# Two key chunks' squares and norms placed ahead of the first query weights' split

## What was changed

On ScalarE the squares of chunks 0 and 1 move ahead of the high part of the first query weights. On VectorE the norms of both chunks move ahead of the low part of these weights, each directly behind its own mean of squares, and the rotation of chunk 1 moves ahead of the low part of the value weights. No instruction is added or removed, and the orders of TensorE, GpSimd and the DMA queues stay.

```diff
@@ ScalarE @@
             key_high()
-            query_high(0)
             square(0)
             square(1)
+            query_high(0)
             value_high()
             query_high(1)
             values_out(0)
@@ VectorE @@
             key_low()
             masks()
+            mean_squares(0)
+            chunk_norm(0)
+            mean_squares(1)
+            chunk_norm(1)
             query_low(0)
-            mean_squares(0)
-            mean_squares(1)
-            chunk_norm(0)
+            rope(1)
             value_low()
-            chunk_norm(1)
             query_low(1)
-            rope(1)
             mean_squares(2)
             query_high(2)
             query_high(3)
```

## The program it belongs to

```python
x = x + cross_attention0(layernorm(x), context, ...)   # here
x = x + factor_ffn(layernorm(x), ...)
x = x + latent_attention1(layernorm(x), context, ...)
x = x + gated_ffn1(layernorm(x), ...)

def cross_attention0(x, ctx, ...):
    q = rms_norm((x @ wq).reshape(B, L, 16, 128), q_norm_w)
    k = rms_norm((x @ wk).reshape(B, L, 4, 128), k_norm_w)
    v = (x @ wv).reshape(B, L, 4, 128)
    k_ctx = rms_norm((ctx @ wk_ctx).reshape(B, T, 4, 128), k_norm_w)
    v_ctx = (ctx @ wv_ctx).reshape(B, T, 4, 128)
    q, k = rotate(q), rotate(k)
    probs = softmax(q @ concat(k_ctx, k).T / sqrt(128) + causal_mask)
    return (probs @ concat(v_ctx, v)) @ wo
```

## Where the time went without the edit

| what | before |
|---|---|
| median of 3 runs | 177.31 us |
| profiled execution: its own time, span of the slowest core | 176.25 us, 174.4 us |
| PE busy | 151.3 us (87%) |
| DVE busy | 104.1 us (60%) |
| ACT busy | 98.7 us (57%) |
| POOL busy | 89.5 us (51%) |
| `chunk_rms` (L352, POOL), mean of 12 | 1178 ns |
| `chunk_norm` (L969, DVE), mean of 12 | 686 ns |
| `rope`'s first product (L978, DVE), mean of 10 | 926 ns |
| granted TensorE clock | full in all 40 slices |

### Its profile

One profiled execution on the slowest core, in us unless ns is written; L12 is line 12 of the kernel. 1 busy time (PEld: TensorE's weight loads), 2 busy tenths in 40 slices (PEclk: granted clock), 3 DMA queues, 4 the chain that ended last, 5 costly groups with the idle time before them and its releaser, 6 DMA issues. The chain is left out here.

```text
span 174.4 us, 3262 instructions; the slowest of 8 cores (173.0 to 174.4 us)
## 1 busy us (share of the span) xinstructions
PE 151.3 (87%) x1090; PEld 116.3 (67%) x1090; DVE 104.1 (60%) x230; ACT 98.7 (57%) x309; POOL 89.5 (51%) x96
## 2 busy tenths in 40 slices
PE   0484997897999999999989985998999989978993
PEld 0231573484987877999779754785877767665892
DVE  1642899998775775433507478259655522869660
ACT  2126982988689296666337584335763377336320
POOL 1242466675685969786408997459352650052000
PEclk9999999999999999999999999999999999999999
DMA  5999997029981321179844000000000000000000
GB/s 111 281 298 329 354 333 161 1 96 319 286 319 17 116 62 60 60 178 276 331 126 163 2 0 0 4 2 0 4 0 4 0 0 0 4 0 0 0 34 32
DMA packets 5616, 19.03 MB, mean 109 GB/s; under 512 B 1040, under 2 KB 1744, under 8 KB 4832
## 3 DMA queue, kind: packets, MB, share of 16 engines
q1 hardware_dynamic: 5456, 18.76, 34.3%
q10 hardware_dynamic: 144, 0.07, 0.1%
HBM read 18.56 MB, written 0.26 MB: 108 GB/s over the span
## 5 line engine op out<-in xcount | busy, mean ns | idle before, releaser
L373 POOL TENSOR_TENSOR prob<-prob,s_inv 128x512 f32<-128x512 f32 x16 | 17.0, 1065 | 21.2 <-DVE s_inv L1013 19.6
L352 POOL TENSOR_TENSOR rs<-ms,minus_half 128x4 f32<-128x4 f32 x12 | 14.1, 1178 | 10.7 <-DVE ms L946 10.2
L616 ACT ACTIVATE probT<-t_ps 128x512 f32<-128x512 f32 x16 | 9.5, 597 | 11.0 <-PE t_ps L1372 10.9
L360 POOL TENSOR_TENSOR qr<-qc,qs 128x512 f32<-128x512 f32 x10 | 12.7, 1270 | 5.3 <-DVE qs L980 5.3
L1398 PE MATMUL out_ps<-wo,att 128*128 128x256 f32 x64 | 15.2, 381 | 0.0
L567 ACT ACTIVATE sq<-q_ps 128x128 f32<-128x128 f32 x48 | 12.7, 289 | 4.2 <-PE q_ps L113 3.8
L1398 PEld LDWEIGHTS out_ps<-wo,att 128*128 128x128 f32 x64 | 11.5, 190 | 1.6 <-issue 0.4
L603 ACT ACTIVATE prob<-s_ps,s_bias 128x128 f32<-128x128 f32 x32 | 11.3, 376 | 2.2 <-DVE s_bias L988 2.1
L397 POOL TENSOR_TENSOR qf<-qc,qs 128x256 f32<-128x256 f32 x8 | 6.0, 752 | 10.8 <-DVE qs L1071 10.8
L1372 PE MATMUL t_ps<-ident,prob 128*128 128x128 f32 x64 | 9.9, 277 | 1.9 <-POOL prob L373 1.9
L978 DVE TENSOR_TENSOR qc<-qn,cos_w 128x512 f32<-128x512 f32 x10 | 9.3, 926 | 2.8 <-POOL qr L360 2.8
(11 more groups left out here) (244 smaller groups left out, 432.6 us busy)
## 6 DMA issues: line engine op xcount, KB each, us to landing
mla_v<-in_mla_v SPq DMA_DIRECT2D x1, 2560.0 KB, 17.0
wq_raw<-in_wq SPq DMA_DIRECT2D x4, 512.0 KB, 13.9
wo<-in_wo SPq DMA_DIRECT2D x4, 512.0 KB, 17.4
fac<-in_factors SPq DMA_DIRECT2D x7, 256.0 KB, 2.9
mla_q<-in_mla_q SPq DMA_DIRECT2D x1, 1280.0 KB, 7.7
mod_w<-in_mod_w SPq DMA_DIRECT2D x1, 1024.0 KB, 8.8
wg_raw<-in_w_upT SPq DMA_DIRECT2D x1, 1024.0 KB, 11.1
wg_raw<-in_w_inT SPq DMA_DIRECT2D x1, 1024.0 KB, 13.1
```

What stands on the lines that cost most here:

```text
L352: pool.tensor_tensor(rs[:, j % 2], ms[:, j % 2], minus_half[:, 0:G], ALU.pow).then_inc(s["rs_done"], 1)
L360: pool.tensor_tensor(qr[:, n % 2], qc[:], qs[:], ALU.add).then_inc(s["radd_done"], 1)
L373: pool.tensor_tensor(p, p, along(s_inv[:, v % 2, 0:blocks], 2, 512 // blocks), ALU.mult).then_inc(s["pn_done"], 1)
L616: act.activation(probT[:, v % 2], t_ps[:], ACT.Copy).then_inc(s["pt_done"], 1)
```

## On the chip

Slower: a run takes 1.3% more time than it did.

The changed kernel takes 179.56 us against 177.26 us for the kernel before on the same chip. The ratio is 1.0134 with a 95% interval of 1.0101 to 1.0167: slower by about 2 us (1.8 to 3.0 by the interval), outside the forecast range.

The account below looks back on a forecast made before the run. Until about 35 us the square, mean, power, norm, projection loop bounds, mostly on VectorE, then TensorE. 1.0 us gained at chunk 6's projection, some 0.1 lost later: 176.4 us, 8 in 10 between 175.6 and 177.4.

Parts of the forecast that it names:

- squares and norms fill idle time, and the first low part ends near 18.7 us: Before 15.8 us, idle ScalarE and VectorE (4.06 and 2.96 us) take squares and first norm; first low part ends near 18.7.
- the second low part ends near 22.3 us, 0.3 us lost for TensorE: On VectorE, chunk 1's rotation now precedes the second low part, moving its end from 21.98 to 22.3; TensorE loses 0.3 us.
- GpSimd's sum is out of the way by 21.3: GpSimd's rotation sum, before at 23.33 to 24.62, no longer delays chunk 2's mean; about 1.05 us of VectorE's path goes.
- behind this the next projections get about 1.0 us: Chunk 2's norm comes 1.1 us earlier; its projection gains 0.5 us, the next about 1.0, including chunk 6's.
- ScalarE's order as what the changed kernel loses by: Rival in the follow-up experiments: ScalarE's early squares, ahead of the first high part, cause the loss; no chance given.
- The strongest way to slower: Second norm late through GpSimd's table products or power, first low part past 19.2 by half a microsecond: 177.9 us.

## Afterwards

### Why the prediction was wrong

**What was forecast.** 176.4 us, by 1.0 us gained at the projection of chunk 6: idle VectorE filled, and a collision between GpSimd's rotation sum and VectorE's small mean of chunk 2 gone. Measured: 179.56 us against 177.26, ratio 1.0134 (1.0101 to 1.0167).

**The main cause.** VectorE makes the second query weights' low part, which TensorE needs for the second query projection, too late. Behind both norms now come the first low part, the rotation of chunk 1 and the value weights' low part, and then GpSimd's sum for that rotation blocks the second low part itself. On the eight cores the low part took 2.28 to 2.31 us instead of 1.21 to 1.22 and ended 2.8 us later in the median (23.6 against 20.8), and the projection started at 23.5 to 24.9 us instead of 20.4 to 22.1, with TensorE waiting 1.35 to 2.54 us for it, 2.3 or more on six cores. Only a part of this is won back before chunk 6. From there the delay goes to the end: TensorE is full from 46 us on (33.84 of 34 us to 80 us before, 33.83 after).

With the rotation moved back behind the low part the kernel took 178.07 us (1.0070), and the projection started at a median of 21.3 us. With the rotation moved early in the old kernel, and with it only the norm that it needs, it took 179.12 us (1.0142), as much as the whole change. So about half of the loss goes away with the rotation. The other half belongs to the early squares and norms; how it splits between the two is open. The parts don't add: squares alone cost 1.49%, norms alone 1.43% (two executions, 0.26 to 2.60%), rotation alone 1.42%, all together 1.34%. The stretches show why. With the squares alone the second low part ended 1.8 us later and the way from it to chunk 6 grew by 0.9 us; with the rotation alone it ended 2.8 us later and that way shrank by 1.76 us at full clock. Each part changes what GpSimd's sum runs beside.

**The step that squares and norms fill idle time, and the first low part ends near 18.7 us, just inside the start of the first query projection at 19.18.** The low part ended between 18.8 and 20.2 us, and the projection started 0.6 us later in the median (19.4 against 18.9); on six cores it started 0.14 or 0.15 us behind the end of the low part. The 19.18 was the start on the slowest core of the profiled execution, where the first query weights landed late; six of the other seven cores started it between 18.0 and 18.9. The same core had misled on the squares. There the product of chunk 1 was complete at 13.7 us, a microsecond ahead of the weights; on the other seven it was complete at 13.6 to 15.8 us, on each behind the time at which its weights could be rounded (13.0 to 13.5). So on seven cores the early squares had to wait for TensorE, and made the high part of the weights wait with them: ScalarE began it at 15.0 to 16.9 us in the changed kernel. The slack was read from the one core that had it.

**The step that the second low part ends near 22.3 us, 0.3 us lost for TensorE.** This is the step that failed. Its order of instructions was right, and two terms were missing: 1.07 us for the collision, and some 1.2 us for the reference, as the other cores had this low part done at 20.2 to 21.4 us (median of all 20.8), not at 21.98. TensorE started the second query projection 2.6 us later in the median, not 0.3.

**The step that GpSimd's sum is out of the way by 21.3.** It was in the way instead. On core 4 it was released at the end of the rotation, 0.16 us behind the start of the value weights' low part (20.60), waited for that one's end (21.82), ran to 22.94, and the second low part, started at 21.73, ended at 24.01, 1.07 us behind the sum. The Trainium skill, "SBUF — State Buffer", section "Who interferes with whom", has VectorE instructions with two SBUF inputs contend with GpSimd instructions that read SBUF, the one that starts first holding the port for its whole length; the three ends in this trace follow one another just so. I had seen the collision in the old trace and took it for a cost of the small mean. It is a cost of the sum beside VectorE's work, and here it moved with the sum. With the sum put later, the low part took 1.22 us, and the power of chunk 2 took 3.12 us instead on six cores. That kernel took 178.36 us (1.0068), but its cores' spans were those of the changed kernel once cores of like clock are compared (175.0 and 175.2 us above 0.99, 176.3 and 176.3 at or below), so what the collision costs at the end is not shown.

**The step that behind this the next projections get about 1.0 us.** The gain came, and it was larger than forecast, but it started from a point 2.8 us late. The forecast has the low part 0.3 us later and chunk 6 still 1.0 earlier, 1.3 us gained between them; measured on the cores at full clock were 1.76 us (10.07 to 10.09 against 11.83 to 11.85). VectorE had given more: the norm of chunk 2 came 2.3 to 2.6 us behind the low part instead of 4.9, as rotation and collision now lie ahead. TensorE could not use all of it, as it is then full: 3.00 of 3 us over 25 to 28 us on every core, against 1.90 to 2.58 before. Chunk 6 so started about 1.0 us later at full clock, not 1.0 earlier. The 1.05 us that the sum took from the mean was also the price on one core alone: on the seven that I had not looked at the mean took 0.59 to 1.10 us behind 0.30 to 0.80 us of waiting for ScalarE's squares. And that wait had a use: it let GpSimd's sum go first. Where VectorE came later than the squares, its mean went first and the sum took up to 3.45 us: on all eight cores with the squares alone moved, and on one with the rotation moved back.

**What was not in the forecast: TensorE's clock.** Behind 2.3 to 2.5 us of idle time cores 4, 5 and 7 were granted 0.51 to 0.60 of the full clock over 25 to 28 us, which is its lower level (1.2 of 2.4 GHz) most of that time; matmuls of 512 columns then followed one another at 0.43 instead of 0.23 us, and the stretch from the second query projection to the next query chunk took 6.2 us on core 4 and 4.7 us on core 2, whose clock stayed full. That is 1.5 us more, core 4 being the slowest of the eight; chunk 6 of these three started at 35.1 to 35.6 us, against 33.5 to 33.9 us on four of the five others. The Trainium skill, "TensorE: Matmul & The Clock Gate", Part 1, has an idle TensorE fall to 1.2 GHz; the falls here are behind idle time, though cores 1, 2 and 3 idled for 2.5 us too and kept the full clock. The clock is not needed for the loss. With the squares alone moved no core fell in this stretch, and the kernel took 179.53 us (1.0149). And over the comparable executions the cores with a mean clock of 0.99 or less had a mean span of 176.3 us in the changed kernel and 174.8 in the one before, the others 175.2 and 173.6: 1.5 to 1.6 us of loss at like clock. The rest goes with how many cores fell, 24 of 32 against 33 of 112.

**The rivals.** ScalarE's order as what the changed kernel loses by falls: with the first high part ahead of the squares again and the rest as changed, the kernel took 181.35 us, slower still. In the old order of VectorE the early squares do cost time (179.53 us). The strongest way to slower that the forecast named (the first low part late by half a microsecond, 177.9 us) happened in size. With the rotation moved back that low part ended as late (18.9 us in the median of both), and the kernel took 178.07 us: it can be a part of the half that stayed, not of the half that went.

### What to carry to other kernels

Idle time in front of an instruction is free only for work whose own inputs are there: the squares and norms that filled VectorE's gap wait for a matmul, ScalarE and GpSimd in turn, and what TensorE needs next stood behind them. When a producer is released earlier, look at what its consumer on another engine will then run beside: here the collision did not vanish, it moved to an instruction that TensorE waits for. Read slack from all cores: here the slowest core rounded its first query weights at 14.7 us and the others at 13.0 to 13.5, and a change that only fits behind the late load is late on the rest. And when a time comes out as expected, check the stretch that was meant to give it.

### What the runs showed of the hardware

One and the same sum on GpSimd took 1.26 to 3.45 us, by what VectorE ran beside it: 1.29 when it started ahead of VectorE's mean, 2.18 behind one low part, 3.45 when a mean, two roundings and a low part followed each other without a gap. Tenths of a microsecond decide, and not alone: with the rotation moved back the sum started 0.50 us ahead of the mean on core 3 (1.29 us) and 0.16 us behind it on core 2 (3.45 us), but 0.14 us behind it on core 5, where it was let in earlier (1.78 us) and the two roundings took 2.39 instead of 1.28 us. GpSimd's power of chunk 2 took 1.39 us beside the roundings in the changed kernel. With the sum put behind it, it took 3.12 us beside the same ones on six cores, at the same offset of 0.24 us from the mean, but 1.38 us on cores 2 and 4, where VectorE had waited 0.67 and 1.24 us ahead of its mean; why is open.
